# Thirteen pairs of units for eight in a fused attention and feed-forward kernel, with the row sums of later batches on GpSimd

### What does this kernel compute?

```python
x = x + tanh(g_xattn[0]) * xattn(layernorm(x), ctx_1024, Wq, bq, Wk, bk)
x = x + tanh(g_ffn[0]) * ffn(layernorm(x), gate_w, up_w, down_w, gate_s, up_s, down_s)

def xattn(t, feat, Wq, bq, Wk, bk):
    query = einsum('bnc,dc->bnd', feat, Wq) + bq
    key = einsum('bnc,dc->bnd', feat, Wk) + bk
    attention = softmax(einsum('bnd,bmd->bnm', query, key), axis=-1)
    return einsum('bln,bmn->blm', t, attention)

def ffn(x, gate_w, up_w, down_w, gate_s, up_s, down_s):   # weights are -1, 0 or 1
    g = einsum('th,ih->ti', xf, gate_w) * gate_s
    u = einsum('th,ih->ti', xf, up_w) * up_s
    return einsum('ti,hi->th', silu(g) * u, down_w) * down_s
```

### What was edited?

- Pairs: units 4 to 9 of batch 1 and units 0 to 9 of batches 2 and 3 (3 + 5 + 5 = 13 pairs in place of 8). Units 0 and 1 get weight sums too, in the memory of batch 0's rows; the row sums of batch 1 lie in that of batch 3's rows.
- The down products go over from a lag of one step to one of three at steps NU + 2 and NU + 3, and no longer at the last step of batch 1 and the first of batch 2.
- The row sums and low pieces of batches 2 and 3 go from VectorE to GpSimd, each group of them behind the left gate sum of a named pair; so do the final additions of batches 1 and 2. VectorE keeps those of batch 1, and makes all weight sums in steps 9 to 14 in place of 17 to 21.
- The factor 512 of the second norm's pieces is put into its variance, so the pieces are plain copies and subtractions. The statistics of the second norm have two buffers.
- The scaling of a paired batch's results (`scale_out`) goes from the pair at unit 1 to that at unit 2, with other places between the sums. In the first unit ScalarE makes the high half of the hidden tile, and VectorE its low half and the last rows (`x1`), ahead of the weight checks of units 2 and 3.

The diff, cut to its core:

```diff
-PAIRED, PAIRS = (2, 3), 4
+PAIRED = {1: 4, 2: 0, 3: 0}
...
-LAG3 = 2 * NU
+LAG3 = NU + 3
...
-        W_sums = nc.alloc_sbuf_tensor_at("W_sums", [P, 2 * PAIRS, SUMS, H], f16, offset=wraw_at)
+        W_sums = nc.alloc_sbuf_tensor_at("W_sums", [P, NU - 3, SUMS, H], f16, offset=wraw_at)
+        W_sums01 = nc.alloc_sbuf_tensor_at("W_sums01", [P, 2, SUMS, H], f16, offset=rows01_at)
...
-            if b in PAIRED and 1 <= i <= 2 * PAIRS:
-                return (b - PAIRED[0]) * PAIRS + (i - 1) // 2
+            if b in PAIRED and PAIRED[b] <= i <= NU - 2:
+                return sum((NU - 1 - PAIRED[a]) // 2 for a in range(1, b)) + (i - PAIRED[b]) // 2
...
+        def rows_block(b, piece, blk):
+            home = rows16[3] if b == 1 and blk.start >= T1 else rows16[b]
+            return home[:, piece, blk, :, :, :]
...
+        def sums_before(n):
+            return SUMS * (3 if n % NU < 2 else (1, 1, 2, 2)[(n % NU - 2) // 2])
...
-                turn(b, T1, sums_hi, sums_lo, 2 * (b - PAIRED[0]), sums_in)
+                if b == 3:
+                    sp.wait_ge(p4_done, pair_of(2 * NU - 2) + 1)
+                turn(b, T1, sums_hi, sums_lo, 2 * (b - 1), sums_in)
...
                 if u == 8:
                     turn_rows(1)
+            turn_sums(1)
...
                     turn_rows(2)
                     turn_sums(2)
                     turn_rows(3)
-                if b == 1:
                     turn_sums(3)
...
-                pe.wait_ge(sums_in, (b - PAIRED[0] + 1) * TURN)
-                pe.wait_ge(w_summed, 2 * SUMS)
+                pe.wait_ge(sums_in, b * TURN)
+                pe.wait_ge(w_summed, sums_before(n))
...
             norm(1)
+            hidden_hi(0)
             weights_hi(2)
             act.wait_ge(mix_done, B * T)
-            hidden_hi(0)
             weights_hi(3)
             for n, p in steps():
                 b, i = n // NU, n % NU
                 if p is not None:
                     keep_p1(p)
-                    if b == 2 and i in (1, 3):
-                        row_sums_hi(3, i // 2)
-                    if i >= 5:
-                        shift(b, i - 5)
+                    if n == NU + 4:
+                        norm_hi(2, 0)
+                        norm_hi(2, 1)
+                    if n == NU + 6:
+                        row_sums_hi(2, 0)
+                        row_sums_hi(2, 1)
+                    if n == NU + 8:
+                        norm(3, (0, 1, 2))
+                    if n == 2 * NU:
+                        norm_hi(3, 0)
+                        norm_hi(3, 1)
+                    if n == 2 * NU + 2:
+                        row_sums_hi(3, 0)
+                        row_sums_hi(3, 1)
+                    if b > 1 and i in (4, 6):
                         shift(b, i - 4)
+                        shift(b, i - 3)
                     silu_pair(n, p)
...
-                if NU - 1 <= n < NU - 1 + T:
-                    norm(2, (n - NU + 1,))
-                if n in (NU + 3, NU + 4):
-                    norm_hi(2, n - NU - 3)
-                if n in (NU + 4, NU + 5):
-                    row_sums_hi(2, n - NU - 4)
-                if b < 2 and SHIFT_AFTER <= i < SHIFT_AFTER + T:
-                    shift(b, i - SHIFT_AFTER)
-                if NU + 6 <= n < NU + 6 + T:
-                    norm(3, (n - NU - 6,))
-                if n in (2 * NU - 1, 2 * NU):
-                    norm_hi(3, n - 2 * NU + 1)
+                if n < NU and i >= SHIFT_AFTER:
+                    shift(0, i - SHIFT_AFTER)
+                if n in (NU - 2, NU - 1):
+                    row_sums_hi(1, n - NU + 2)
+                if n in (NU, NU + 1):
+                    shift(1, 2 * (n - NU))
+                    shift(1, 2 * (n - NU) + 1)
+                if n in (NU + 2, NU + 3):
+                    norm(2, (2 * (n - NU - 2), 2 * (n - NU - 2) + 1))
+                if n == 2 * NU - 1:
+                    norm(3, (3,))
...
+                u = (slice(2, 6), slice(6, 10), slice(0, 2))[g]
+                sums = (W_sums[:, 0:4, :, :], W_sums[:, 4:8, :, :], W_sums01[:, :, :, :])[g]
...
             x1(B - 1, 0)
             weights_check(1)
+            hidden_lo(0)
             x1(B - 1, 1)
+            x1(B - 1, 2)
+            x1(B - 1, 3)
             weights_check(2)
-            x1(B - 1, 2)
-            hidden_lo(0)
-            x1(B - 1, 3)
             weights_check(3)
             for n, p in steps():
                 b, i = n // NU, n % NU
                 if p is not None:
+                    second = b > 1 and i == 2
                     gate_left(n, p)
                     u2(p)
-                    if n == 2 * NU + 5:
-                        norm_lo(3, 1)
+                    if second:
+                        scale_out(b - 1, 0)
                     u5(p)
+                    if second:
+                        scale_out(b - 1, 1)
                     gate_right(p)
-                    if i == 1:
-                        scale_out(b - 1, 0)
+                    if second:
+                        scale_out(b - 1, 2)
                     up_right(n, p)
-                    if i == 1:
-                        scale_out(b - 1, 1)
+                    if second:
+                        scale_out(b - 1, 3)
                     up_left(p)
                     hidden_of_pair(n, 0, p)
                     hidden_of_pair(n, 1, p)
-                    if i == 1:
-                        scale_out(b - 1, 2)
-                        scale_out(b - 1, 3)
                     hidden_lo(n)
                     hidden_lo(n + 1)
-                    if n == 2 * NU + 3:
-                        norm_lo(3, 0)
-                    if n == 2 * NU + 7:
-                        row_sums_lo(3, 0)
+                    if n == NU + 4:
+                        row_stats2(3, (2, 3))
+                        variance2(3)
+                    if n == NU + 6:
+                        shift2(3)
                     continue
                 hidden(n)
                 hidden_lo(n)
@@ -1090,47 +1107,28 @@
                     weights_check(n + AHEAD)
                 if n in (2, 3):
                     norm_lo(1, n - 2)
-                if n in (NU - 3, NU - 2):
-                    row_stats2(2, (2 * (n - NU + 3), 2 * (n - NU + 3) + 1))
+                if n == NU - 3:
+                    row_sums(1)
                 if n == NU - 2:
-                    variance2(2)
+                    weight_sums(0, (1, 3))
+                    row_sums_lo(1, 0)
                 if n == NU - 1:
-                    shift2(2)
-                    dve.wait_ge(w_checked, NU)
+                    weight_sums(0, (2, 4))
+                    row_sums_lo(1, 1)
                     V.reduce_sum(oddp[:, :], odd[:, :], AX.X).then_inc(odd_summed, 1)
                 if n == NU:
                     for t in range(T):
                         scale_out(0, t)
-                if n in (NU + 1, NU + 2):
-                    row_stats2(3, (2 * (n - NU - 1), 2 * (n - NU - 1) + 1))
+                if n == NU + 1:
+                    row_stats2(2)
+                    variance2(2)
                 if n == NU + 2:
-                    variance2(3)
+                    weight_sums(1, (1, 3))
+                    shift2(2)
+                    weight_sums(1, (2, 4))
                 if n == NU + 3:
-                    row_sums(2, (T1, T3))
-                if n == NU + 4:
-                    row_sums(2, (T2, T4))
-                    shift2(3)
-                    norm_lo(2, 0)
-                if n == NU + 5:
-                    norm_lo(2, 1)
-                    row_sums_lo(2, 0)
-                if n == NU + 6:
-                    row_sums_lo(2, 1)
-                    weight_sums(0, (1,))
-                if n == NU + 7:
-                    weight_sums(0, (3, 2))
-                if n == NU + 8:
-                    weight_sums(0, (4,))
-                    weight_sums(1, (1,))
-                if n == NU + 9:
-                    weight_sums(1, (3, 2))
-                if n == 2 * NU - 1:
-                    weight_sums(1, (4,))
-                    row_sums(3, (T1,))
-                if n == 2 * NU:
-                    row_sums(3, (T3, T2, T4))
-                if n == 2 * NU + 9:
-                    row_sums_lo(3, 1)
+                    weight_sums(2, (1, 3, 2, 4))
+                    row_stats2(3, (0, 1))
...
+            def beside_pair(n):
+                pool.wait_ge(gate_left_kept, pair_of(n) + 1)
+
+            def row_sums(b):
+                pool.wait_ge(normed, (b + 1) * T)
+                pool.wait_ge(sums_lo, 2 * (b - 1))
+                G.tensor_tensor(T_sums[:, 0, :, :], block_of_rows(0, RIGHT), block_of_rows(0, LEFT), ALU.subtract).then_inc(t_summed, 1)
+                G.tensor_tensor(T_sums[:, 2, :, :], block_of_rows(1, RIGHT), block_of_rows(0, RIGHT), ALU.subtract).then_inc(t_summed, 1)
+                pool.wait_ge(t_summed, (b - 1) * SUMS + 1)
```

(119 more changed lines are left out.)

34 lines of the change are left out of this document (18 added, 16 removed).

### What did one profiled run look like?

One profiled execution on the slowest core, in us unless ns is written; L12 is line 12 of the kernel. 1 busy time (PEld: TensorE's weight loads), 2 busy tenths in 40 slices (PEclk: granted clock), 3 DMA queues, 4 the chain that ended last, 5 costly groups with the idle time before them and its releaser, 6 DMA issues. The chain is left out here.

```text
span 311.6 us, 4317 instructions
## 1 busy us (share of the span) xinstructions
PE 300.3 (96%) x1626; PEld 186.4 (60%) x1626; DVE 226.1 (73%) x367; ACT 156.0 (50%) x236; POOL 53.0 (17%) x49
## 2 busy tenths in 40 slices
PE   7999999999979999999999999999999999999992
PEld 6688888877634444444444444776774477677441
DVE  2879788978787775646758545899988249987744
ACT  3797568895556556444345455552453213255310
POOL 1346625353000000015100000051000005100020
PEclk9999999999999999999999999999999999999998
DMA  7913950560554593000313800300461100300003
GB/s 274 425 46 119 419 207 0 146 123 2 156 189 166 187 214 134 2 0 0 137 35 72 164 2 0 69 1 0 92 180 36 34 0 3 135 3 1 2 0 140
DMA packets 30408, 30.48 MB, mean 98 GB/s; under 512 B 26032, under 2 KB 26288, under 8 KB 28976
## 3 DMA queue, kind: packets, MB, share of 16 engines
q1 hardware_dynamic: 30096, 29.64, 31.5%
q10 hardware_dynamic: 288, 0.52, 0.5%
HBM read 19.67 MB, written 4.19 MB: 77 GB/s over the span
## 5 line engine op out<-in xcount | busy, mean ns | idle before, releaser
L413 PE MATMUL sc<-rows,W 128*128 128x512 f16 x448 | 101.1, 379 | 0.1
L461 PE MATMUL slot<-W,hid 128*128 128x512 f16 x346 | 88.1, 379 | 1.7 <-DVE hid L995 1.7
L413 PEld LDWEIGHTS sc<-rows,W 128*128 128x128 f16 x448 | 43.6, 98 | 53.2 <-issue 1.3
L713 ACT ACTIVATE hid<-work 128x512 f16<-128x512 f32 x44 | 27.7, 629 | 65.7 <-DVE work L990 49.3
L461 PEld LDWEIGHTS slot<-W,hid 128*128 128x128 f16 x346 | 33.7, 98 | 30.6 <-DVE hid L995 2.2
L995 DVE TENSOR_TENSOR hid<-work,hid 128x512 f16<-128x512 f32 x44 | 34.6, 794 | 19.0 <-ACT hid L713 18.8
L395 PE MATMUL slot<-mixT,xs 128*128 128x512 f32 x192 | 45.0, 392 | 0.0
L990 DVE SCALAR_TENSOR_TENSOR work<-sc,usc,craw 128x512 f32<-128x512 f32 x28 | 21.0, 749 | 27.2 <-issue 14.1
L395 PEld LDWEIGHTS slot<-mixT,xs 128*128 128x128 f32 x192 | 35.7, 188 | 7.2
L1260 POOL TENSOR_TENSOR xraw<-X,xraw 128x512 f32<-128x512 f32 x13 | 17.2, 1339 | 107.3 <-DVE xraw L1048 107.2
L421 PE MATMUL sc<-rows,W_sums 128*128 128x256 f16 x256 | 33.2, 273 | 1.3 <-DVE craw L1005 1.3
(11 more groups left out here) (105 smaller groups left out, 322.0 us busy)
## 6 DMA issues: line engine op xcount, KB each, us to landing
wraw<-wu SPq DMA_DIRECT2D x11, 768.0 KB, 4.5
xraw<-xT SPq DMA_DIRECT2D x4, 1024.0 KB, 5.3
X<-x SPq DMA_DIRECT2D x4, 1024.0 KB, 10.4
out<-xraw SPq DMA_DIRECT2D x3, 1024.0 KB, 3.9
craw<-ctxT SPq DMA_DIRECT2D x3, 512.0 KB, 6.3
out<-xraw SPq DMA_DIRECT2D x3, 256.0 KB, 2.6
craw<-ctxT ACTq DMA_DIRECT2D x2, 256.0 KB, 3.9
rows<-pieces SPq DMA_TRANSPOSE x24, 3.2
```

What stands on the lines that cost most here:

```text
L413: last = MM(sc[:, m, :], gate_up_weight(i, m, k), rows.rearrange("p e t l -> p (e t) l"), start=(k == 0 and ap == HI), stop=(k == T - 1 an ...
L461: return MM(slot[:, t, :], hid16[:, hp, n % T, t * P:(t + 1) * P], down_weight(n), start=(n % NU == 0 and hp == HI), stop=(stop and hp == LO))
L713: A(hid16[:, HI, n % T, :], hid[:, n % 2, :], ACT.Copy).then_inc(hid_hi, 1)
```

### How long did it take before?

| | |
|---|---|
| device time, median of 3 runs (lowest to highest) | 313.15 us (313.12 to 313.84) |
| the profiled execution: its time, its span | 313.61 us, 311.6 us |
| TensorE matmul busy | 300.3 us (96%) x1626, mean granted clock 0.996 |
| VectorE busy | 226.1 us (73%) x367 |
| ScalarE busy | 156.0 us (50%) x236 |
| GpSimd busy | 53.0 us (17%) x49 |
| GpSimd addition of 128x512 f32 (L1260), mean | 1.34 us |
| GpSimd subtraction of 128x1024 f32 (L1216) | 2.41 us |
| VectorE sum of 128x512 f32 (L871), of 128x1024 f16 weights (L891 to L897) | 0.68 us each |
| VectorE low piece of 128x1024 (L851, L875) | 1.22 us |
| VectorE's ten instructions of one undisturbed pair, together | 7.4 us |
| DMA transpose of pieces, issue to landing, median | 3.2 us |

### What happened to the run time?

Run time went down by 0.98%.

The changed kernel takes 310.41 us (median of 4 runs, 309.59 to 310.84), beside 313.13 us (4 runs, 312.79 to 313.84) of the kernel before on the same chip: a ratio of 0.9902, 95% interval 0.9878 to 0.9926, so 2.7 us less. The profiled execution took 310.39 us, its span 308.6 us.

A forecast was written before the change was run, and what follows sets the result against it. The prediction took TensorE to bound the kernel wherever the change acts. It summed 313.15 - 3.95 - 1.7 - 1.3 + 0.8 + 1.2 + 0.2 = 308.4 us, between 306.6 and 311.0 us.

The forecast's parts named there:

- five more pairs in place of ten single units: On TensorE, turning two singles into a pair saves 0.79 us, so five more pairs save 3.95 us.
- the stall ahead of and in batch 1's first pairs: VectorE's 5.6 us of weight sums and statistics, crowded into two singles before batch 1's first pair, stall TensorE 1.2 us.
- one more change from pair to single: One more change of TensorE from pair to single was charged at 0.2 us.
- the wait of 1.7 us in the first unit: TensorE's 1.7 us wait for the first hidden tile's low half should vanish, as its rows go out before the checks.
- The boundaries between batches: At batch boundaries 1.3 us of stalls goes with GpSimd's additions moved; 0.4 us comes at each of two, behind the up sum.
- GpSimd beside the pairs: GpSimd's row work, about 5 us a pair, mostly ends before VectorE's hidden tiles and costs little while TensorE has slack.
- the way to slower, VectorE pacing all thirteen pairs: GpSimd's work slips onto every pair's hidden tiles, VectorE's work grows to 10.1 us, kernel about 315 us; slower 0.04.

### Why the time fell by 2.7 us and not by the 4.7 us forecast

**Main cause, forecast rightly.** The kernel is faster because TensorE bounds it and does five more pairs in place of ten single units. Before, a pair was 9.57 us from start to start and two single units 10.36 us; after, a pair again 9.57 us and a single unit 5.18 us. 5 x 0.79 = 3.95 us is the forecast's term, and the accounts of the trace close with it: from step 32 to the last unit, where one pair more lies, TensorE took 1.16 us less, 0.79 us for the pair and 0.37 us for the boundary between batches; from step 12 to step 32, where four pairs more lie, it took 0.64 us less, 3.16 us for the pairs and 0.51 us for the boundary, less 3.03 us of stall in batch 1.

**The step that failed most: the stall ahead of and in batch 1's first pairs.** The forecast charged 1.2 us of stall there, and 0.2 us for one more change from pair to single. The change to single cost 0.18 us, as forecast. The stall was 2.85 us: the first pair began 0.27 us late, its third product came 1.32 us late behind the hidden tile of step 14, and its sixth and that of the second pair 0.63 us each, behind the left gate sum. Together that is 3.03 us. With batch 1's six units left single and everything else in place, TensorE went from step 12 to step 32 in 96.73 us in place of 97.40 us and waited for nothing in the batch: three pairs worth 2.37 us had cost 3.0 us. The forecast named the crowd of VectorE work there, and it was a cause: with the weight sums spread over steps 10 to 13 and 21, and the shift of the second norm first in its step, the stretch fell to 95.96 us and both waits for the left gate sum went. What it missed was the chain across engines. The silu of step 14 could have been made over 3 us sooner, but stood behind norm rows that waited for a 0.15 us shift, which stood behind two weight sums on VectorE. With the norm put behind it the silu came 3.6 us sooner, counted from step 13 (5.9 us in place of 9.5 us), and the stretch fell by 0.87 us, though TensorE then waited 1.11 us for the copy of the first product, which stood behind the norm rows. And the whole chain was late because a low half at step 12 took 1.71 us in place of 0.69 beside GpSimd's additions; with those additions made later the stretch fell by 0.92 us. These three overlap and don't add up. What all three together would give was not run.

The Trainium skill, "PSUM — Partial Sum Buffer", Engine vs sequencer instructions, says that the queues of ScalarE, VectorE and GpSimd are strict first in, first out; by that rule a ready silu can't pass a norm that waits, and the trace agrees: ScalarE stood idle for 2.04 us ahead of the norm at 154.30 us and made the silu only at 155.73 us.

**The second step that failed: the wait of 1.7 us in the first unit.** The forecast took the longest wait of TensorE before (for the low half of the first hidden tile) as gained whole. It did vanish, but from unit 1 to unit 4 TensorE took 16.82 us in place of 17.44 us, 0.62 us less, and with the old order alone put back 17.56 us. The reason: behind that wait stood a second one that the first had covered. The silu of unit 1 (88.11 us) came behind ScalarE's conversion of unit 3's weights to f16 (86.72 us), itself waiting for a load. Making the silu first only sent the wait on to unit 3 (1.31 us for the next silu behind the next conversion, 17.02 us for the stretch). By the traces the loads of weights, into two buffers freed in turn by VectorE's checks, pace this stretch; a third buffer was not run. The new order gave 0.6 to 0.7 us.

**The boundaries between batches were forecast well.** The forecast let 1.3 us of stall go and 0.8 us come. Before, the two delays measured 0.86 and 0.72 us from start to start; after, 0.35 us each, at the down matmuls that wait for the last scaling behind the wide up sum. The first boundary before, then after:

```profile
212.75 1.05 PE L421 MATMUL sc<-rows,W_sums 128*128 128x256 f16 x8 [0.70 <-DVE craw L1005]
```

```profile
209.11 0.60 PE L475 MATMUL slot<-W,hid 128*128 128x512 f16 x2 [0.18 <-DVE xraw L1064]
```

That is 0.9 us gained, where 0.5 us was forecast.

**GpSimd beside the pairs was forecast rightly to be cheap, and the way to slower, VectorE pacing all thirteen pairs, did not come.** GpSimd's row work took 4.2 to 5.2 us a pair. It reached into VectorE's two scalings of the pairs at steps 15 and 17 (2.18 and 2.30 us in place of 1.41 us). In the first of them VectorE did fall behind: 10.18 us from its left gate sum to the next pair's, against 9.57 us of TensorE, with 0.8 us from GpSimd and 1.8 us of statistics in it, and the wait in the second pair stands at its end. With the weight sums moved and GpSimd's work the same no pair waited, so GpSimd's share cost time at most on top of VectorE's backlog; its part in that one wait was not run by itself. Where GpSimd was shown to cost time was beside single steps, at a place that the change had not moved: the additions of batch 0.

**Sum.** Of the 4.75 us forecast, 3.95 us of pairs came; the first unit gave 1.1 us less than its 1.7 us, batch 1 cost 1.6 us more than its 1.4 us, and the boundaries gave 0.4 us more. That makes 2.4 us, and the traces show 2.34 us outside the code that the change leaves alone; the medians say 2.7 us, with an interval of 2.3 to 3.8 us.

### What carries over to other kernels?

Do not credit the removal of a wait with the whole wait: here one of 1.7 us gave 0.6 to 0.7 us. Look at what else would have been late by then, on the engine that makes the next tile, and credit only the distance to the second wait. Where preparation for a cheaper scheme is put ahead of it, follow the tiny instructions (a shift of 128x4) through every engine to the tile that the bound engine needs next; here a 0.15 us instruction behind two sums held two norm rows on ScalarE, and through them a silu that could have been made over 3 us sooner. And price each use of the scheme by itself: ten of the thirteen pairs paid, the three of the first paired batch did not, in this order of work.

### What did the runs show of the hardware?

- A VectorE instruction that reads two tensors from SBUF is held up by a GpSimd instruction at work: the low half of step 12 took 1.71 us beside GpSimd's additions and 0.69 us without them. GpSimd's fourth addition ended at 147.36 us (142.39 + 4.97), and the low half, started at 146.20 us, ended at 147.91 us, 0.55 us later, about as if it had begun when GpSimd ended; in three more kernels with the additions at this place the low half also ended 0.55 us behind the last addition. VectorE instructions with one input from PSUM were not held up: the wide up sum took 1.22 us beside GpSimd as elsewhere. It works the other way too: four GpSimd additions took 4.97 us mostly beside scalings from PSUM and 6.30 us beside low halves and a pair's scalings. The Trainium skill, "SBUF — State Buffer", SBUF: two separate sides, calls the shared ports an exclusive lock, held for a whole instruction, between a GpSimd instruction that reads SBUF and a VectorE instruction with two SBUF inputs; these rows agree with it.
- A GpSimd subtraction of 128x1024 with an f16 input and an f16 result took 2.13 us, and with all f32 2.41 us; VectorE takes 1.22 us.
- A wait costs TensorE a little more than its idle time: the 0.47 us of idle before the sixth product delayed its start by 0.63 us, and the 1.15 us before the third by 1.32 us.
